# A transformer layer on one core: prologue loads and splits regrouped, quantisation steps and the next x moved, idle matmuls added

**Trace summary.** How to read it: one execution, slowest core, us unless ns; L and a number is a source line. 1 busy time by engine, 2 the same in 40 slices (tenths; PEclk the granted TensorE clock), 3 DMA queues, 4 the chain that set the end, 5 groups by cost and what they waited for, 6 DMA issues and landing times.

```text
span 763.8 us, 19944 instructions
## 1 busy us (share of the span) xinstructions
PE 717.2 (94%) x6538; PEld 531.9 (70%) x6538; DVE 523.0 (68%) x1013; ACT 468.2 (61%) x811; POOL 450.8 (59%) x1174
## 2 busy tenths in 40 slices
PE   4699999999999999999999999999999999999993
PEld 3466767876787677776678767776778766787672
DVE  5755746678648875688666786488756886558537
ACT  4566766476646766577664767467665776647531
POOL 4155666468646675567664776456754677636850
PEclk9899999999999999999999999999999999999997
DMA  6500000000100001000010001000010000100010
GB/s 146 111 3 3 2 3 16 2 2 2 28 14 0 1 0 42 0 0 0 1 42 0 1 0 28 14 0 1 0 42 0 0 1 0 29 2 2 1 29 15
DMA packets 16239, 11.19 MB, mean 15 GB/s; under 512 B 1563, under 2 KB 15403, under 8 KB 16093
## 3 DMA queue, kind: packets, MB, share of 16 engines
q1 hardware_dynamic: 15534, 8.80, 4.6%
q0 software_dynamic: 640, 1.69, 1.1%
HBM read 8.32 MB, written 2.16 MB: 14 GB/s over the span
## 4 chain that ended last, share of the span: by engine, by line
PE 80%; DVE 8%; ACT 4%; issue 3%; POOL 2%; SPq 1%; DMA 1%; DVEq 0%; ACTq 0%; POOLq 0%
PE ps_scores L880 21%; PE ps_heads L899 17%; PE ps_work L928 10%; PE ps_work L943 8%; PE ps_work L826 6%; PE ps_work L828 5%; PE ps_work L827 5%; PE ps_work L911 5%; PE ps_work L909 2%; DVE qn L1253 1%; DVE q_lo L1271 1%; ACT k_hi L661 1%; PE ps_work L965 1%; POOL probs L527 1%; POOL added L541 1%
## 5 line engine op out<-in xcount | busy, mean ns | idle before, releaser
L527 POOL TENSOR_SCALAR_AFFINE_SELECT probs<-probs 128x128 f32<-128x128 f32 (+1 forms) x512 | 132.6, 295 | 243.0 <-ACT probs L623 235.2
L623 ACT ACTIVATE probs<-ps_scores 128x1024 f32<-128x1024 f32 (+2 forms) x192 | 170.1, 887 | 81.9 <-PE ps_scores L880 81.3
L551 POOL TENSOR_TENSOR added<-added,probs 128x258 f32<-128x258 f32 (+2 forms) x384 | 165.3, 437 | 20.1
L899 PE MATMUL ps_heads<-probs,v_sb 128*64 128x512 f32 (+4 forms) x1280 | 156.8, 388 | 1.0 <-POOL probs L527 1.0
L899 PEld LDWEIGHTS ps_heads<-probs,v_sb 128*64 128x64 f32 x1280 | 82.1, 136 | 81.6 <-issue 70.3
L541 POOL TENSOR_TENSOR added<-probs 128x386 f32<-128x386 f32 x128 | 115.2, 921 | 0.0
L880 PE MATMUL ps_scores<-q_hi,k_hi 64*128 64x512 f32 (+4 forms) x640 | 103.9, 321 | 0.0
L646 ACT ACTIVATE r_s<-ps_work 128x512 f32<-128x512 f32 x64 | 38.4, 599 | 106.3 <-PE ps_work L911 106.2
L1236 DVE TENSOR_REDUCE ss<-sq 128x16 f32<-128x1024 f32 x64 | 77.9, 1217 | 23.4 <-ACT sq L635 22.7
L880 PE MATMUL ps_scores<-q_lo,k_hi 64*128 64x512 f32 (+4 forms) x640 | 93.5, 288 | 0.0
L880 PE MATMUL ps_scores<-q_hi,k_lo 64*128 64x512 f32 (+4 forms) x640 | 92.9, 287 | 0.0
(11 more groups left out here) (178 smaller groups left out, 1393.0 us busy)
## 6 DMA issues: line engine op xcount, KB each, us to landing
x_in<-in_L_attn_x_dram SPq DMA_DIRECT2D x8, 256.0 KB, 2.8
x<-in_L_attn_x_dram SPq DMA_DIRECT2D x8, 256.0 KB, 2.9
out_dram<-g_s SPq DMA_DIRECT2D x7, 256.0 KB, 2.4
heads<-in_L_attn_Wkv_dram SPq DMA_DIRECT2D x2, 512.0 KB, 5.7
k_rows<-in_krows_dram POOLq DMA_DIRECT2D x2, 493.9 KB, 13.1
heads<-in_L_attn_Wq_dram SPq DMA_DIRECT2D x1, 512.0 KB, 8.1
wout_sb<-in_L_attn_Wout_dram SPq DMA_DIRECT2D x1, 512.0 KB, 16.1
k_rows<-in_krows_dram POOLq DMA_DIRECT2D x2, 164.6 KB, 6.6
```

The source lines that it names most:

```text
L527: last = pool.affine_select(out=tk, in_=tk, compare_op=ALU.is_ge, fill=0.0, base=0, pattern=[[1, width]], channel_multiplier=-1)
L551: pool.tensor_tensor(a[:, at:], a[:, at:], p[:, PCOL[kt]:PCOL[kt] + QN[kt]], ALU.add) \
L623: act.activation(probs_sb[v % 2][:, :, p0:p0 + CW[j]], ps_scores[:, k % 4:k % 4 + 2, 0:CW[j]], ACT.Exp) \
L899: mm = pe.matmul(ps_heads[HALF[half], Q0[kt]:], v_sb[:, kt, h0:h0 + DH], probs[u % 2][half][:, PCOL[kt]:PCOL[kt] + QN[kt]], start=(kt == 0 ...
```

**Old kernel.**

| | before |
|---|---|
| median of 3 runs | 769.91 us |
| the profiled execution, its own time | 765.44 us |
| its span | 763.8 us |
| TensorE (PE) busy | 717.2 us (94%) |
| VectorE (DVE) busy | 523.0 us (68%) |
| ScalarE (ACT) busy | 468.2 us (61%) |
| GpSimd (POOL) busy | 450.8 us (59%) |
| TensorE busy in one batch of the loop (235 to 323 us) | 86.36 of 88 us |
| TensorE busy from 0 to 20, 20 to 32, 32 to 45 us | 8.85, 7.63, 8.84 us |
| granted TensorE clock in those three stretches | 1.00, 0.72, 1.00 |

**Computes.**

```python
x = x + _layernorm(attn(_layernorm(x), norm_g, norm_b, Wq, Wkv, q_scale, k_scale, null_kv, Wout))
x = x + _layernorm(ffn(_layernorm(x), weight, bias))
# attn: xn = layernorm(input) * norm_g + norm_b; q = xn @ Wq; k, v = split(input @ Wkv)
#       q, k = l2norm(q) * q_scale, l2norm(k) * k_scale, null keys and values put in front
#       softmax(q k^T * 8 + bias, causal) @ v @ Wout
# ffn:  blocks of 32: scale = max(max|t| / 7.5, 1e-30); t / scale to the nearest point of the e2m3 grid
#       (a tie goes to the lower point), times scale; then xd @ wd.T + bias
```

**Modification.** In the prologue the identity matrix is loaded ahead of the weights; the k and q weights are loaded and split in halves (K_A and Q_A, K_B and Q_B), norm_g and norm_b get a semaphore of their own, and the rows x_ends come after all weights. GpSimd takes the low parts of V_ALL, K_B and Q_B from VectorE, and asks for the key rows once V_ALL is there. TensorE multiplies a tile of ones 9, 5 and 2 times around the two turns of x, into a place of PSUM that nothing reads. In step 0 of the first batch the projection comes ahead of the first transposes. In every batch but the last the next x is asked for before the values at the end (load_ends). The quantisation keeps its operations; they are spread otherwise over steps 4, 5 and 6.

```diff
...
@@ -378,9 +379,19 @@
                 search()
             return flag
 
-        N_CONST, N_LATE, N_ROWS = 7, 3, 4
+        N_CONST, N_LATE, N_ROWS = 5, 3, 4
         HALF = [slice(0, DH), slice(DH, 128)]
         BIAS = [slice(0, PAD + 1), slice(DH, DH + PAD + 1)]
+        K_A, Q_A, V_ALL, K_B, Q_B = range(5)
+        WEIGHTS = {K_A: (0, slice(0, 512), w_k), Q_A: (1, slice(0, 512), w_q), K_B: (0, slice(512, 1024), w_k),
+                   Q_B: (1, slice(512, 1024), w_q), V_ALL: (2, slice(0, 1024), w_v)}
+
+        def part(i):
+            return w_in[:, WEIGHTS[i][0], WEIGHTS[i][1]]
+
+        def halves(i):
+            return [w[:, WEIGHTS[i][1]] for w in WEIGHTS[i][2]]
+
         block = ctx.enter_context(nc.Block())
 
         @block.sync
@@ -394,18 +405,20 @@
             for i, t in enumerate((q_scale, k_scale)):
                 sp.dma_start(scale_rows[:, DH * i:DH * i + DH], t.rearrange("(a n) -> a n", a=1)).then_inc(scales_in, 16)
             sp.dma_start(x_in[:], one(x_t, 0)).then_inc(x_loaded, 16)
-            sp.dma_start(w_in[:, 0, :], wkv[:, 0:1024]).then_inc(weights_in[0], 16)
             sp.dma_start(ident[:], c_ident).then_inc(ident_in, 16)
-            sp.dma_start(w_in[:, 1, :], wq).then_inc(weights_in[1], 16)
-            sp.dma_start(g_sb[:], norm_g.rearrange("(p a) -> p a", a=1)).then_inc(consts_in, 16)
-            sp.dma_start(b_sb[:], norm_b.rearrange("(p a) -> p a", a=1)).then_inc(consts_in, 16)
+            sp.dma_start(part(K_A), wkv[:, 0:512]).then_inc(weights_in[K_A], 16)
+            sp.dma_start(g_sb[:], norm_g.rearrange("(p a) -> p a", a=1)).then_inc(gb_in, 16)
+            sp.dma_start(b_sb[:], norm_b.rearrange("(p a) -> p a", a=1)).then_inc(gb_in, 16)
+            sp.dma_start(part(Q_A), wq[:, 0:512]).then_inc(weights_in[Q_A], 16)
             for rows in HALF:
                 sp.dma_start(qs_sb[rows, :], q_scale.rearrange("(p a) -> p a", a=1)).then_inc(consts_in, 16)
                 sp.dma_start(ks_sb[rows, :], k_scale.rearrange("(p a) -> p a", a=1)).then_inc(consts_in, 16)
             sp.dma_start(ones2[:], c_ones2).then_inc(consts_in, 16)
+            sp.dma_start(part(V_ALL), wkv[:, 1024:2048]).then_inc(weights_in[V_ALL], 16)
+            sp.dma_start(part(K_B), wkv[:, 512:1024]).then_inc(weights_in[K_B], 16)
+            sp.dma_start(part(Q_B), wq[:, 512:1024]).then_inc(weights_in[Q_B], 16)
             for b in range(B):
                 sp.dma_start(x_ends[NNULL * b:NNULL * b + NNULL, :], x[b, N - NNULL:N, :]).then_inc(ends_in, 16)
-            sp.dma_start(w_in[:, 2, :], wkv[:, 1024:2048]).then_inc(weights_in[2], 16)
             sp.dma_start(wf_sb[:], weight).then_inc(late_in, 16)
             sp.dma_start(bias_sb[:], bias.partition_broadcast(128)).then_inc(late_in, 16)
 
@@ -465,11 +478,12 @@
                 load_x1(0)
 
             def body(c):
+                if not c.last:
+                    sp.wait_ge(normed, c.b * 2 + 1)
+                    sp.dma_start(x_in[:], one(x_t, c.b + 1)).then_inc(x_loaded, 16)
                 if not c.first:
                     load_ends(c, c.b, 1)
                 if not c.last:
-                    sp.wait_ge(normed, c.b * 2 + 1)
-                    sp.dma_start(x_in[:], one(x_t, c.b + 1)).then_inc(x_loaded, 16)
                     if c.first:
                         store_ends(c, 0)
                         store_ends(c, 1)
@@ -491,6 +505,7 @@
         @block.gpsimd
         def _(pool):
 
+            pool.memset(ones_sb[:], 1.0).then_inc(ones_set, 1)
             pool.memset(eps_sb[:], EPS).then_inc(eps_set, 1)
             null4 = null_kv.rearrange("(u a) (n c) d -> c a n d u", a=2, c=2)
             for half in range(2):
@@ -500,11 +515,11 @@
 
             pool.memset(null_v[:], 0.0).then_inc(cleared, 1)
             for t in [t[:] for t in xlnT]:
-                pool.memset(t[:, 0:NNULL].bitcast(F32), 0.0)
-            pool.memset(ones_sb[:], 1.0).then_inc(cleared, 1)
+                blank = pool.memset(t[:, 0:NNULL].bitcast(F32), 0.0)
+            blank.then_inc(cleared, 1)
             pool.memset(v_sb[:, KT - 1, :], 0.0).then_inc(v_ends_cleared, 1)
 
-            pool.wait_ge(weights_in[1], 16)
+            pool.wait_ge(weights_in[V_ALL], 16)
             for s, loaded in enumerate((rows_in, rows_late)):
                 pairs = slice(0, 2) if s == 0 else slice(2, PAIRS)
                 for half in range(2):
@@ -570,6 +585,10 @@
                 pool.sem_inc(rows_set, 1)
 
             def prologue(c):
+                for i in (V_ALL, K_B, Q_B):
+                    pool.wait_ge(w_high[i], 1)
+                    high, low = halves(i)
+                    pool.tensor_tensor(low, part(i), high, ALU.subtract).then_inc(w_low[i], 1)
                 set_rows(c, PAIRS)
 
             def body(c):
@@ -694,20 +713,20 @@
                             continue
                         act.activation(v_sb[:, t, cols], ps_work[:, bank, :], ACT.Copy).then_inc(work_evacuated[bank], 1)
 
-            def split_weights(k, parts):
-                act.wait_ge(weights_in[k], 16)
-                act.activation(parts[0][:], w_in[:, k, :], ACT.Copy).then_inc(w_high, 1)
+            def high_weights(i):
+                act.wait_ge(weights_in[i], 16)
+                act.activation(halves(i)[0], part(i), ACT.Copy).then_inc(w_high[i], 1)
 
             def prologue(c):
                 act.wait_ge(eps_set, 1)
                 rstd_of(var_ready, 0, mv, lnv, var_ln, rstd, rstd_ready)
                 rstd_of(var_ready, 1, mv, lnv, var_ln, rstd, rstd_ready)
-                split_weights(0, w_k)
+                high_weights(K_A)
                 act.wait_ge(cleared, 2)
                 high_x(c, 0)
-                act.wait_ge(consts_in, 16 * N_CONST)
+                act.wait_ge(gb_in, 32)
                 high_x(c, 1)
-                split_weights(1, w_q)
+                high_weights(Q_A)
                 act.wait_ge(ends_var, 1)
                 act.activation(end_ln[:], end_mv[:, 1:2], ACT.Ln, bias=eps_sb[0:ENDS, 0:1]).then_inc(ends_logged, 1)
                 act.wait_ge(ends_logged, 1)
@@ -723,10 +742,12 @@
                 roots(c, 6)
                 high_k(c, PAIRS + 1)
                 squares(c, 7)
+                high_weights(V_ALL)
                 act.wait_ge(qk_scaled, 1)
                 high_q(c, PAIRS)
+                high_weights(K_B)
+                high_weights(Q_B)
                 roots(c, 7)
-                split_weights(2, w_v)
                 act.wait_ge(ends_turned, 1)
                 act.activation(endsT[0][:], ps_heads[:, AT_ENDS], ACT.Copy).then_inc(ends_high, 1)
                 act.wait_ge(late_in, 16 * N_LATE)
@@ -834,7 +855,9 @@
                 cols = slice(128 * (v % PAIRS), 128 * (v % PAIRS) + 256)
                 early = isinstance(c, Prologue) and u > 5
                 if isinstance(c, Prologue) and u < 7:
-                    pe.wait_ge(w_low, 1 if what == "k" else 2)
+                    pe.wait_ge(w_low[K_A if what == "k" else Q_A], 1)
+                if c.first and u in (1, 2):
+                    pe.wait_ge(w_low[K_B if what == "k" else Q_B], 1)
                 if not early:
                     use_work(c, "tok", u)
                     pe.wait_ge(work_evacuated[1], c.late(u))
@@ -966,10 +989,19 @@
                                    start=True, stop=True)
                 mm.then_inc(filled(c, "f", 0), 1)
 
+            def keep_clock(count):
+
+                for i in range(count):
+                    pe.matmul(ps_heads[:, 256:384], ones_sb[:], ones_sb[:], start=True, stop=True)
+
             def prologue(c):
+                pe.wait_ge(ones_set, 1)
+                keep_clock(9)
                 pe.wait_ge(ident_in, 16)
                 turn_x(c, 0, 0)
+                keep_clock(5)
                 turn_x(c, 0, 1)
+                keep_clock(2)
                 project(c, 5)
                 x_turned(c)
                 project(c, 6)
@@ -1011,9 +1043,11 @@
 
             def body(c):
                 for u in STEPS:
+                    if c.first and u == 0:
+                        project(c, 0)
                     if c.ahead(u + 1):
                         turn(c, "qT", u + 1)
-                    if c.ahead(group_of(u)[1]):
+                    if c.ahead(group_of(u)[1]) and not (c.first and u == 0):
                         if u == 6:
                             x_turned(c)
                         project(c, u)
@@ -1030,7 +1064,7 @@
                     if c.behind(u - 1):
                         sums(c, u - 1)
                     if c.first and u == 0:
-                        pe.wait_ge(w_low, 3)
+                        pe.wait_ge(w_low[V_ALL], 1)
                         pe.wait_ge(late_in, 16 * N_LATE)
                     if u != 6:
                         fill(c, c.place(MIDDLE, u))
@@ -1152,6 +1186,7 @@
                     sown.check(S_STEPS)
 
                 dve.wait_ge(consts_in, 16 * N_CONST)
+                dve.wait_ge(gb_in, 32)
```

(69 more changed lines are left out.)

**Estimate beforehand.** The prediction took TensorE to set the loop's pace, its waits nearly all for q_lo. Gains of 8.4, 2 and 1 us made 11.4 off 769.91, rounded down to 10.4: 759.5 us, range 753 to 767.

**Effect.** Run time went up by 2.1%.

The changed kernel took 784.66 us (median of 4 runs, 783.68 to 786.27) beside 768.8 us for the kernel before (median of 4, 765.51 to 771.46). The ratio is 1.0213, with a 95% interval of 1.0174 to 1.0253: it is slower by 2.1%, clear of the noise, and whether by more than 2% the interval leaves open. The profiled execution took 784.8 us, with a span of 783.2 us.

A forecast was written before the change was run, and what follows sets the result against it.

The forecast's parts named there:

- an earlier q_lo: Loop, step 5: moving two of VectorE's three rounding operations brings q_lo forward, 1.2 us in each of seven batches, 8.4 us.
- the next x loaded earlier: Loop: x_in asked for ahead of the wait for the weighted heads; TensorE lost 0.3 us by it, for six batches 2 us.
- 1 us in the prologue: Prologue: earlier projections give back some waiting, against late x_ends, end_stats ahead of q weights and GpSimd's parts; 1 us net.
- the sum itself: Whole kernel: the gains sum to 11.4 us off 769.91, rounded down to 10.4 for what resurfaces elsewhere, giving 759.5 us.
- this place down as idle: Loop: the first rounding operation (0.68 us) goes where VectorE idles for ScalarE's copies of x.
- the copy tmp: Prologue: it stood until 12.41 for constants it doesn't need; earlier projections should give back some, within 1 us net.
- TensorE's wait of 2.7 us for qn: Prologue, first step: earlier projections should give back some of this wait, within the 1 us net.
- The strongest way to lose: Prologue: late x_ends, key rows and GpSimd's parts hold it 8 us longer, loop waits reappear behind ScalarE; 773 us.

**Why the prediction was wrong.**

The prediction was 759.5 us: 8.4 us off for an earlier q_lo (the low part of the scaled q, for which TensorE's transposes waited in the loop), 2 us for the next x loaded earlier and 1 us in the prologue, rounded down. The kernel took 784.66 us, slower by 2.1%.

**The main cause.** The 16 matmuls of ones lengthen TensorE's code ahead of the loop, and in its new place each of the loop's 5 jumps back leaves TensorE idle: 15.0 us in five waits of about 3 us that no event of another engine ended, and behind each a stretch at half the clock. Unexecuted matmuls alone, put into a skipped branch of the kernel before, brought the same 15.0 us and raised it from 768.64 to 795.98 us. With the changed kernel's code shifted on by 48 unexecuted matmuls the waits were gone and it took 760.5 us; with the matmuls of ones taken out it took 758.43 us. The queue q8, which loads instructions, moved 66 packets in both kernels with the waits and 21 or 22 in the three without, so what TensorE waits for is read to be its instructions.

**The step that failed** is the sum itself. It took it, without a reason, that what stands ahead of the loop can't change the time of the loop, and so put the 16 matmuls' length in the code at nothing. In its place the runs showed 5.0 us at each of the five jumps, 25 us in all.

**The size of it.** VectorE's operation that makes heads (the weighted values over their sums) starts at the same point of each batch, and the mean of five periods of the loop is 89.55 us before (from 141.88 to 589.64), 93.39 us changed, 88.40 us in both of the changed versions without the waits (48 unexecuted matmuls more, or no matmuls of ones), and 95.38 us in the kernel before with its 16 unexecuted matmuls. So a jump cost 93.39 - 88.40 = 5.0 us in the changed kernel and 95.38 - 89.55 = 5.8 us in the kernel before: about 3 us of waiting and the rest for the slow stretch and what follows it.

**Why this place is bad** is only partly shown. Without the waits queue q8 loaded nothing between 200 and 600 us, so that the loop ran from instructions already held; with them it loaded 45 packets more over 5 jumps, 9 for each. The 16 matmuls of ones show in the profile as 32 matmuls and 32 loads of weights, 64 instructions; a shift by 64 brings the waits, and one by 64 and another 192 doesn't. The traces also show one load more ahead of the first jump: q8 moves a packet between 198 and 202 us in the changed kernel, whose batch ends at 202.98, and between 199 and 203 us in the kernel before with its code shifted, while none of the three kernels without the waits loads one from 193.5 to 640 us.

The page "Runtime: NRT & Kernel Launch" of the Trainium skill, section "Instruction fetch mechanics", says that TensorE holds 128 KiB of instructions, 2048 of them, first in first out, loaded in sequence in blocks of 16 KiB or 256 instructions. It also says that a jump whose target lies outside the current window of two pages has to load the target before it goes on. The trace agrees with the blocks (66 packets, 1.08 MB) and with a stall at a jump, but not with two pages: the kernel before jumped back over its whole loop five times without a load. In 90 us of the loop its profile counts 814 matmuls and 815 loads of weights, so a batch has about 1,620 of them. By the page's 256 to a block that is an estimated 6.3 of the 8 blocks held, with the program's waits and jumps on top. That the one load more then pushes the jump's target out, depending on where in a block the loop begins, is argued and fits; no run measured at which shift it turns.

**The earlier q_lo and x: right in kind, too large.** The prediction took off 1.2 us for q_lo and 0.3 us for x in a batch of the loop, 1.5 us in all. Without the waits at the jumps the period fell by 89.55 - 88.40 = 1.15 us; no run takes the two apart. In the version without the matmuls of ones TensorE's waits for q_lo, from 45 us to the end of the last batch, fell from 10.3 to 1.3 us; but its waits for qn rose from 1.4 to 2.5 us, and 1.5 us for xlnT_lo, six waits of up to 0.3 us, are new. One of the quantisation's rounding operations was moved ahead of VectorE's copy xlnT_lo and holds it up a little: in one batch of the changed kernel the copy started at 172.06 us, 0.21 us behind the end of that operation. The prediction had this place down as idle and counted nothing for it.

That the kernel without the matmuls of ones took 758.43 us, close to the 759.5 us forecast, is partly luck: its profiled execution is 8.0 us shorter in span than that of the kernel before (755.8 and 763.8 us), while the medians are 10.2 us apart.

**The prologue: the 1 us came out without the matmuls of ones, by another way than the one named.** The first heads came 54.36 - 53.38 = 0.98 us earlier in the kernel without them. The prediction looked for it in the copy tmp and in TensorE's wait of 2.7 us for qn. The copy came 0.6 us earlier (11.80 instead of 12.41 us), but the wait for qn stayed at 2.7 us; the wait for q_lo between 2 and 45 us, 1.8 us before, is gone, since the projection of the first step now comes ahead of the transposes that need q_lo. With the matmuls of ones and without the waits the first heads came 2.5 us later than before. The prediction saw neither their slow stretch nor their length in the code; it had no term for them.

**The strongest way to lose** was named as late loads and GpSimd's parts of the weights holding the prologue 8 us longer, with 773 us as its time. The first heads of the changed kernel started at 55.81 us, 1.45 us later than before: the loss was not there.

**What to carry to other kernels.**

A loop on one engine can depend on where its code begins: after any change ahead of it, even in a branch that is never entered, compare the packets of the instruction queues and look for waits for "issue" at the jump. If they appear, shift the code by something that isn't executed before judging the change; here 48 matmuls in a branch never entered turned 784.66 into 760.5 us with the same work. A change that gains 1 us a batch can be hidden by 5 us at each jump.

**What the runs showed of the hardware that was not expected.**

- 16 matmuls that are never executed made a kernel of 768.64 us slower by 3.5% (interval 2.9 to 4.1%). In the changed kernel, where the 16 are executed, 48 unexecuted ones more or leaving out the 16 took the waits away (760.5 and 758.43 us instead of 784.66).
- A jump of the loop left no gap in TensorE's timeline where the loop ran without loads of instructions (the next instruction started at 203.97, after one at 203.88), and 3.26 us of idle time where they came.
- Behind those few microseconds of idleness the granted clock was down: 1.00 in the 92 us up to the jump, 0.50 from 206 to 210 us, and 0.50 behind each of the other four jumps.
- Matmuls on a tile that nothing needs brought the first projections to the full clock (256 columns in 0.28 us instead of 0.41), but then the slow stretch lay in the value projections (a granted clock of 0.51 instead of 0.87 from 32 to 45 us).
